# New places for every piece of work in five engines' queues of a two-layer sequence model

### What does this kernel compute?

```python
x = L0_attn_x                                   # 32 sequences x 512 tokens x 256, float32
x = x + L0_attn(layernorm(x))                   # per token: kv = K^T V over 16 heads of 16, split in two halves,
                                                # w = Q1 kv1 - lambda Q2 kv2, RMS norms, W2 gelu(W1 attn) + attn
x = x + layernorm(x) @ ternary(weight).T * scale
x = x + L1_attn(layernorm(x))                   # 2 directions x 4 layers of MinGRU, then a fusion product
x = x + gelu(layernorm(x) @ w1 + b1) @ w2 + b2  # 256 -> 1024 -> 256

def _mingru(x, Wz, bz, Wh, bh):
    z = sigmoid(x @ Wz.T + bz); h_tilde = tanh(x @ Wh.T + bh)
    return linear_scan(clip(1 - z, 1e-8, 1 - 1e-8), z * h_tilde)
```

### What does the change do?

No instruction is changed. The times by which each engine's pieces are sorted get new values, on every engine; the distance of the two sequences of a pair and of the tiles is as it was. The diff is whole.

```diff
 
 TIMES = {
     "pe": {
-        "A": {"t1": 2.272, "qk": 3.057, "v": 3.272, "t2": 13.295, "w1": 15.328, "w2": 17.282, "t3": 19.907,
-              "ffn": 21.13, "t4": 22.927},
-        "M": {"z": (0.003, 1.272), "h": (0.654, 1.274), "turn": (3.264, 3.269), "back": (4.584, 4.654)},
-        "S": {"fuse": ((31.737, 31.891, 32.19, 32.266), (52.105, 52.419, 52.51, 52.548)),
-              "f_t": ((34.875, 36.973), (54.673, 54.803)),
-              "f_g": ((37.432, 37.931, 40.208, 41.145, 42.209, 42.221, 43.306, 44.467), (55.386, 56.568, 56.905,
-             57.459, 58.763, 59.734, 60.786, 61.419)),
-              "f_o": ((46.176, 46.651, 47.822, 48.973), (63.496, 64.392, 66.185, 67.376))},
+        "A": {"t1": 2.809, "qk": 2.974, "v": 3.42, "t2": 14.078, "w1": 15.515, "w2": 17.471, "t3": 20.029,
+              "ffn": 21.004, "t4": 23.171},
+        "M": {"z": (0.236, 1.388), "h": (0.831, 1.449), "turn": (3.355, 3.371), "back": (4.832, 4.835)},
+        "S": {"fuse": ((32.091, 32.362, 32.744, 32.764), (52.512, 52.539, 52.706, 52.788)),
+              "f_t": ((36.472, 37.289), (54.748, 54.937)),
+              "f_g": ((37.666, 38.153, 40.367, 41.117, 42.363, 42.501, 44.171, 45.214), (55.84, 56.623, 56.933,
+             57.479, 58.951, 59.743, 60.839, 61.747)),
+              "f_o": ((46.494, 46.661, 47.937, 48.866), (63.582, 64.82, 66.798, 68.457))},
     },
     "act": {
-        "A": {"xn": 1.451, "t1": 2.035, "relu": 2.521, "v": 3.08, "exp": 2.98, "sqa": 8.194, "sqb": 11.829,
-              "g3": 12.74, "t2": 14.131, "w1": 16.212, "n2": 18.804, "t3": 20.178, "n3": 22.192, "t4": 22.462},
-        "M": {"z": (0.209, 1.228), "h": (0.622, 1.437), "a": (0.493, 1.411), "norm": (3.67, 3.688, 3.693, 3.831),
-              "back": (4.28, 4.3)},
-        "S": {"f_n": ((32.949, 33.134, 33.313, 33.48), (53.171, 53.917, 53.944, 54.037)),
-              "f_t": ((36.782, 37.249), (55.181, 55.301)),
-              "f_g": ((37.585, 37.862, 40.337, 41.024, 41.996, 43.385, 44.083, 44.578), (55.861, 56.576, 58.039,
-             58.639, 59.277, 60.853, 61.08, 62.751))},
+        "A": {"xn": 1.73, "t1": 2.337, "relu": 3.098, "v": 3.4, "exp": 3.261, "sqa": 8.507, "sqb": 11.987,
+              "g3": 12.788, "t2": 14.129, "w1": 15.948, "n2": 19.149, "t3": 20.359, "n3": 21.534, "t4": 22.895},
+        "M": {"z": (0.189, 1.378), "h": (0.66, 1.53), "a": (0.453, 1.513), "norm": (3.744, 3.871, 3.879, 3.88),
+              "back": (4.536, 4.601)},
+        "S": {"f_n": ((32.62, 32.795, 33.127, 33.391), (52.724, 53.106, 53.251, 53.446)),
+              "f_t": ((37.097, 37.203), (54.523, 54.956)),
+              "f_g": ((37.765, 37.818, 40.456, 41.502, 42.118, 43.643, 44.558, 45.503), (56.123, 56.663, 58.404,
+             58.776, 59.474, 60.982, 61.209, 62.419))},
     },
     "dve": {
-        "A": {"elu": 3.194, "kvp": 3.602, "kvr": (4.383, 5.483), "kv": 6.298, "wp": (6.543, 7.075),
-              "wr": (6.676, 7.347), "rmsa": 9.424, "at1": 10.317, "at": 11.189, "rmsc": 13.383, "x2": 17.696,
-              "bn2": 17.809, "mv2": 18.281, "x3": 20.612, "bn3": 21.088, "mv3": 21.177},
-        "M": {"nb": 1.532, "clip": 1.75, "scan": (2.006, 2.05), "stat": (2.688, 2.779, 3.046, 3.067), "mean": 3.103},
-        "S": {"ln1": (-37.454, -19.875), "x4": ((32.014, 32.423), (52.129, 52.292)), "f_ln": (32.538, 52.453),
-              "out": ((46.055, 47.166, 47.936, 48.405), (64.256, 65.355, 66.312, 67.951))},
+        "A": {"elu": 3.409, "kvp": 3.696, "kvr": (4.524, 5.357), "kv": 5.654, "wp": (6.378, 7.16),
+              "wr": (6.662, 7.456), "rmsa": 8.018, "at1": 10.108, "at": 11.268, "rmsc": 13.009, "x2": 17.686,
+              "bn2": 17.835, "mv2": 17.922, "x3": 20.593, "bn3": 20.733, "mv3": 20.805},
+        "M": {"nb": 1.518, "clip": 1.747, "scan": (1.846, 1.964), "stat": (2.692, 2.748, 2.814, 2.963),
+              "mean": 3.216},
+        "S": {"ln1": (-37.349, -19.902), "x4": ((31.869, 32.331), (51.988, 52.099)), "f_ln": (32.43, 52.147),
+              "out": ((45.977, 47.084, 48.136, 48.562), (63.935, 64.526, 66.306, 68.164))},
     },
     "pool": {
-        "A": {"kvg": (3.484, 4.391, 4.551, 4.803), "rmsa": 9.324, "rmsb": 12.101, "rmsc": 16.148, "mv2": 17.461,
-              "mv3": 21.314},
-        "M": {"mean": 3.308},
-        "S": {"ln1": (-36.812, -18.889), "keep": (2.449, 3.195, 6.754, 10.38, 21.786, 23.142, 26.206, 29.523),
-              "f_ln": (33.052, 52.848), "xb": (39.094, 58.826)},
+        "A": {"kvg": (3.811, 4.509, 4.868, 5.165), "rmsa": 9.847, "rmsb": 12.067, "rmsc": 16.442, "mv2": 18.126,
+              "mv3": 21.418},
+        "M": {"mean": 3.65},
+        "S": {"ln1": (-36.591, -18.651), "keep": (2.534, 3.491, 7.335, 9.572, 21.463, 23.337, 27.088, 30.555),
+              "f_ln": (32.528, 52.897), "xb": (35.227, 59.088)},
     },
     "sp": {
         "A": {},
         "M": {},
-        "S": {"load": (-50.173, -35.324), "store": (47.145, 67.559)},
+        "S": {"load": (-47.934, -31.777), "store": (41.702, 60.326)},
     },
 }
```

### What did one profiled run look like?

The page is one execution under the profiler, slowest core; times in us unless marked ns, Lnnn a source line. Parts: engine busy times, 40 slices in busy tenths (PEclk is TensorE's granted clock), DMA queues, the critical chain, the costliest instruction groups (busy, mean ns, idle before and its releaser), DMA issues.

```text
span 4681.3 us, 67634 instructions
## 1 busy us (share of the span) xinstructions
PE 4394.0 (94%) x18178; PEld 2791.9 (60%) x18178; DVE 4270.6 (91%) x6809; ACT 3073.5 (66%) x5691; POOL 3103.6 (66%) x3620
## 2 busy tenths in 40 slices
PE   3678999999999999999999999999999999999998
PEld 1345656666665666666566665666666566666665
DVE  7999999999999999999999999999999999998442
ACT  2456677666677666767766676776666766666553
POOL 4767777676777677677776777777677776766210
PEclk7789999999999999999999999999999999999999
DMA  2000000000000000000000000000000000000000
GB/s 85 5 5 5 5 10 10 4 7 10 11 10 10 11 1 11 10 10 10 10 7 4 11 10 11 10 10 2 10 11 10 10 11 10 1 14 1 10 5 10
DMA packets 35685, 47.63 MB, mean 10 GB/s; under 512 B 1440, under 2 KB 34336, under 8 KB 34848
## 3 DMA queue, kind: packets, MB, share of 16 engines
q1 hardware_dynamic: 34368, 39.09, 2.6%
q10 hardware_dynamic: 864, 3.35, 0.2%
HBM read 25.66 MB, written 16.78 MB: 9 GB/s over the span
## 4 chain that ended last, share of the span: by engine, by line
PE 47%; DVE 34%; issue 16%; POOL 1%; ACT 1%; DVEq 0%; DMA 0%; ACTq 0%; POOLq 0%
PE ph L1035 9%; PE pz L1035 9%; PE pf L967 8%; DVE prod L783 7%; DVE gh L876 6%; PE tu L1054 6%; PE a L967 5%; DVE prod L755 4%; PE pf L1091 4%; DVE m_st L883 3%; DVE wv L791 3%; PE tu L967 3%; PE tu L1065 3%; DVE kv L767 2%; DVE ga L867 2%
## 5 line engine op out<-in xcount | busy, mean ns | idle before, releaser
L442 POOL TENSOR_TENSOR prod_g<-ve,qk 128x512 f32<-128x512 f32 x512 | 859.4, 1698 | 70.6 <-DVE qk L742 67.5
L411 POOL TENSOR_TENSOR m_rs<-m_mv,consts 128x4 f32<-128x4 f32 x256 | 69.1, 270 | 1031.7 <-DVE m_mv L891 1031.7
L876 DVE TENSOR_TENSOR_SCAN gh<-ga,gh 128x512 f32<-128x512 f32 x512 | 735.1, 1473 | 10.1 <-DVE ga L867 6.9
L1035 PE MATMUL pz<-hs,wgru 128*128 128x512 f32 x1536 | 724.5, 594 | 0.0
L1035 PE MATMUL ph<-hs,wgru 128*128 128x512 f32 x1536 | 723.2, 593 | 0.0
L407 POOL TENSOR_TENSOR r<-r,neg_half 128x16 f32<-128x16 f32 (+1 forms) x256 | 703.1, 2746 | 20.0
L611 ACT ACTIVATE ga<-pz,bz_half 128x512 f32<-128x512 f32 x512 | 352.9, 689 | 482.6 <-PE pz L1035 481.6
L633 ACT ACTIVATE mn<-tu,m_rs 128x256 f32<-128x256 f32 x1024 | 506.6, 563 | 176.1 <-POOL m_rs L415 176.0
L791 DVE TENSOR_REDUCE wv<-prod 128x128 f32<-128x2048 f32 x256 | 583.5, 2279 | 3.9
L783 DVE TENSOR_TENSOR prod<-qk,kv 128x2048 f32<-128x2048 f32 x256 | 584.6, 2284 | 0.4
L640 ACT ACTIVATE hs<-tu,cols 128x512 f32<-128x512 f32 x512 | 374.0, 785 | 211.9 <-PE tu L1065 211.6
(11 more groups left out here) (118 smaller groups left out, 8973.3 us busy)
## 6 DMA issues: line engine op xcount, KB each, us to landing
xa<-in_x SPq DMA_DIRECT2D x32, 512.0 KB, 4.1
out_x<-xf SPq DMA_DIRECT2D x32, 512.0 KB, 4.4
wgru<-in_wgru SPq DMA_DIRECT2D x1, 4096.0 KB, 24.1
ff<-in_ff ACTq DMA_DIRECT2D x2, 1024.0 KB, 12.4
wqkv<-in_wqkv SPq DMA_DIRECT2D x1, 768.0 KB, 7.9
w12f<-in_w12f ACTq DMA_DIRECT2D x1, 768.0 KB, 8.9
wfuse<-in_wfuse SPq DMA_DIRECT2D x1, 512.0 KB, 24.8
rows<-in_rows ACTq DMA_DIRECT2D x1, 392.0 KB, 3.4
```

The costliest lines, as they stand in the source:

```text
L442: nc.gpsimd.tensor_tensor(first_d[:, d], v_dh[:, d].unsqueeze(2).broadcast_to([P, 2, HD, H]), k_eh.unsqueeze(1).broadcast_to([P, 2, HD, H] ...
L876: nc.vector.tensor_tensor_scan(h_t, a_t, h_t, 0.0, ALU.mult, ALU.subtract)\
L1035: last = nc.tensor.matmul(zh[z][:, :], wgru[:, v, z, i, c * P:(c + 1) * P], src[:, i], start=i == 0, stop=i == C - 1)
```

### What were the times without the change?

| | |
|---|---|
| median of 3 runs | 4684.45 us (4678.06 to 4685.61) |
| profiled execution: its own time, and its span | 4683.11 us, 4681.3 us |
| TensorE matmul busy | 4394.0 us, 94% |
| VectorE busy | 4270.6 us, 91% |
| ScalarE busy | 3073.5 us, 66% |
| GpSimd busy | 3103.6 us, 66% |
| granted TensorE clock | 0.98 over the span |
| scans, 512 | 735.1 us busy, mean 1473 ns |
| GpSimd K-V products, 512 | 859.4 us busy, mean 1698 ns |

### What happened to the run time?

Run time went down by 1.5%.

The kernel after takes 4614.49 us (median of 4 runs, 4611.42 to 4615.86) against 4683.07 us before in the same comparison: ratio 0.9854, 95% interval 0.9837 to 0.9871. That is 68.6 us less, three times the forecast change of 22 us; the time lies inside the forecast range.

The account below looks back on a forecast made before the run. VectorE and TensorE were taken to bound alternate quarters, a filled TensorE saving some 85 us of 4684. A quarter of that, about 22 us, with most of the scan collision staying, gave 4662 us, range 4595 to 4740.

Parts of the forecast that it names:

- Two engines hold the end by turns, and a filled TensorE would save about 85 us: Steady state: VectorE fills one quarter, TensorE the next; a perfectly filled TensorE saves 2.5 of 136 us, some 85 of 4684.
- So I expect most of this collision to stay.: VectorE's scan pair against GpSimd's products, 3.78 us against 2.31 without, about 1.5 us a tile: most of this loss was to remain.
- TensorE's wider feed-forward products and earlier ternary product return a quarter of the 85 us.: TensorE's feed-forward products spread wider and ternary product earlier, against VectorE's 4.10 us idle: about 22 us saved.
- The strongest way to the other side: VectorE's heads' sum of squares behind the scans stalls: 1 us a tile, 128 us, half on the path, about 4750 us.

### Why the size was wrong: the gain came from ScalarE's queue

**The main cause.** The kernel became 68.6 us faster because ScalarE's square of the attention tile, which feeds GpSimd's row normalisation, no longer stands between a unit's third and fourth normalisation but behind the fourth. (In the kernel after it stands behind one more activation, too.) Moved behind the fourth alone in the kernel before, it gave 4620.16 us of 4680.73; put back alone in the kernel after, it gave 4682.83, the time of before. The chain behind it has four links, each seen in the timeline. The square now lands behind the start of VectorE's product for K-V. GpSimd's addition is then held, or comes so late, that it ends only with that product; before, it had started ahead of the product, and the power behind it was held instead. One more serial step (0.89 us) and a slower residual addition (1.41 for 0.81 us) remain afterwards. So GpSimd's three K-V products start 1.7 us behind the first scan's start, not 0.5, no K-V product comes between the two scans, and the pair takes 2.84 us instead of 3.78. Over the whole kernel the scans lost 77.2 us of VectorE's time. A wait on GpSimd alone, with all orders as before, moved the products behind both scans in 56 of 89 tiles and gave 4607.49 us of 4682.27, so what counts is when these products start, and not anything that ScalarE finishes earlier.

**Two engines hold the end by turns, and a filled TensorE would save about 85 us.** Right in the main. The gain of 68.6 us is 81% of that bound, and the wait on GpSimd alone gave 74.8 us, 88%; TensorE's busy time rose from 978.4 to 991.5 of 1000 us in the steady state. Between 2000 and 2272 us of the kernel before, TensorE lost 3.2 of its 5.7 idle us in the two quarters in which VectorE was busy over 67.5 of 68 us; shortening VectorE's work was the lever.

**"So I expect most of this collision to stay."** This is the step that failed. The collision of scans and K-V products was named and measured at 1.5 us a tile, and was then put into the sum at nothing, because GpSimd's and VectorE's sequences around it had hardly changed. Both were read rightly; but an order is no start time. GpSimd's products stand in its queue behind the row normalisation, which waits for an input from ScalarE, and ScalarE's order was looked at only for another square, that of the heads. A mean of 0.60 us a tile came back (77.2 us over 128 tiles).

**TensorE's wider feed-forward products and earlier ternary product return a quarter of the 85 us.** This term, the whole of the forecast gain, was not borne out as a gain of its own. With all new places but the square's, VectorE's waits for the ternary product did fall, from 46.9 to 19.1 us in 3000 and from 4.4 to 1.8 us for the longest, and the kernel took 4682.83 us: no gain. With the square alone moved, these waits stayed (51.9 us, the longest 4.4) and the kernel took 4620.16 us. TensorE's old order inside the kernel after cost 29 us and VectorE's 19, which shows that these orders are fitted to the rest, and not how much of the 68.6 us they would bring alone. What is left for all places but the square's is some 8 us, the difference of 68.6 and 60.6, and the two intervals overlap. So the forecast had the direction right by luck: the term that it rested on gave nothing, and the term that it put at nothing gave nearly all.

**The strongest way to the other side was that the heads' sum of squares, right behind the scans, stalls VectorE where TensorE is behind.** VectorE does stand idle before it, but rarely: 8.1 us in 2000 us, 1.3 us at most each time, against the 1 us a tile that was feared. The profile names no engine that it waited for.

The Trainium skill, in "GPSIMD Engine Reference", section "Key points", says that GpSimd shares its SBUF interfaces with VectorE, with contention against VectorE instructions that have two SBUF inputs or run in a two-port mode. The trace agrees: the power, 0.55 us when free, took 2.72 us beside VectorE's product and clip. Scans and K-V products, each with two inputs, lengthened each other (3.78 us for two scans, 5.55 for three products), while three products beside a reduction, a short addition and statistics took 3.71 us.

### What carries over to other kernels?

Where two engines share a port, look for the pair of instructions that lengthen each other, and then ask what sets the start of the one that is off the critical path; that trigger may sit on a third engine. A single wait that holds such a piece back until the critical pair is over can give as much as a new order of everything: here 74.8 us against 68.6, with 3.39 us a tile of idle time on the engine that waits. When a diff moves many pieces, follow each input of the colliding pieces through the diff, before summing up anything else.

### What did the runs show of the hardware?

- A small GpSimd instruction beside VectorE's product with two inputs ended only when that product was over: the addition of one column took 1.86 us and ended 0.05 us after the product (2.28 us). The power took 2.72 us and ended 0.04 us after the clip behind the product.
- Scans on VectorE and K-V products on GpSimd came out as if they took turns. In one tile of the kernel before the scans took 1.63 and 2.22 us and the products 2.18, 2.19 and 1.26; apart, in the kernel with the wait on GpSimd, they took 1.20 to 1.23 and 1.26 to 1.27. The ends of scan, product, scan and product lay 1.06 to 1.09 us apart. So a mean over the pair (1.89 us a scan) hides what one K-V product between two scans costs: about 1 us (2.22 against 1.22).
- Because of this, the end of the chain jumps when two starts change order. GpSimd's addition started 0.32 us ahead of the product before (2022.76 against 2023.08) and 0.47 us behind it after (2025.66 against 2025.19), and this moved the start of the three products, counted from the product's start, from 3.43 to 4.63 us. A smaller shift does it: with the square alone moved, an addition that started 0.08 us behind the product was already the one held, and in the kernel before the power was the one held up to an addition 0.25 us ahead.
